# Idle products, high parts and turns placed elsewhere around the attention of a batch-looped vision block

## What was changed

Five things are changed. In all batches but the last, the two idle products of the second pass are left out, with one wait. The high parts of queries and keys are made on VectorE, just ahead of the low parts, rather than on ScalarE. The turn of step 3 comes after the exponentials of group 7 rather than of group 4. The first batch's queries and keys are moved by 24 DMAs for each of three head groups, each started when its own low part is there, rather than by 24 DMAs for all. In the last batch's second pass, 14 half units of the first pass have an idle product after each, and group 7 has four; the wait for mrow_in moves ahead of group 0, and a wait for mlate_in comes before the idle products in group 7.

```diff
+FILLED_LAST = 7
-FILLED_SCORES = (1, 1)
-FILLS_H = 1
+TURNS_AT = 7
@@ sync
-            def spread_all(bt):
-                sp.wait_ge(high_in, 3 * bt + 3)
-                sp.wait_ge(low_in, 3 * bt + 3)
-                for to, w, s, jh, n, src in pieces:
-                    ...
-                    sp.dma_start(to[at:at + HD, jh::2, :].bitcast(F32),
-                                 src[first:first + HD, :, :].bitcast(F32)).then_inc(qk_spread[2], 16)
-                ...
-            spread_all(0)
+            for g in range(QUADS):
+                spread_group(0, g)
@@ vector
-            def rest(bt, g):
-                dve.wait_ge(high_in, 3 * bt + g + 1)
+            def parts(bt, g):
+                dve.wait_ge(raw_full, 3 * bt + g + 1)
                 if not is_first(bt):
                     dve.wait_ge(qk_spread[g], 16 * 24 * bt)
+                nc.vector.tensor_copy(high[:, g, :], raw[:, g % 2, :]).then_inc(high_in, 1)
+                dve.wait_ge(high_in, 3 * bt + g + 1)
                 nc.vector.tensor_tensor(low[:, g, :], raw[:, g % 2, :], high[:, g, :].bitcast(F32),
                                         ALU.subtract).then_inc(low_in, 1)
@@ scalar
-            def high_part(bt, g):
-                ...
-                nc.scalar.activation(high[:, g, :], raw[:, g % 2, :], ACT.Copy).then_inc(high_in, 1)
                         if n % TILES == 0 and n > 0:
                             leave(n // TILES - 1)
-                            if nxt is not None and n == TILES:
-                                turns(nxt, 3)
-                        if bt is not None and n - 1 in QK_STEPS:
-                            high_part(bt, QK_STEPS[n - 1])
+                        if nxt is not None and n == TURNS_AT:
+                            turns(nxt, 3)
@@ tensor, attention
-                        if (n, s) == FILLED_SCORES and bt is not None:
-                            idle(1)
                     if n == H_AT and bt is not None:
                         pe.wait_ge(h_in, bt + 1)
                         transposes(h, hraw, hT_full)
-                        if not is_first(i):
-                            pe.wait_ge(osb_in, i * QUADS)
-                        idle(FILLS_H)
@@ tensor, last_attention
                         scores(k, s, raw[:, s, :]).then_inc(third_full, 1)
+                        if x > 1:
+                            idle(1, psM)
                         t = 2 * tp + s
+                        if n == FILLED_LAST:
+                            pe.wait_ge(mlate_in, LAST + 1)
+                            idle(1, psM)
                 pe.wait_ge(mrow_spread[0], 32 * BATCHES)
+                pe.wait_ge(mrow_in, LAST + 1)
                     if n in LATE_TAIL:
                         ...
+                    if n == FILLED_LAST:
+                        idle(2, psM)
                     if n:
                         weigh(n - 1)
```

More of the change, by code:

```diff
@@ L469, in spread_group @@
                                  src[first:first + HD, g, :].bitcast(F32)).then_inc(qk_spread[g], 16)
-            def spread_all(bt):
-                sp.wait_ge(high_in, 3 * bt + 3)
-                sp.wait_ge(low_in, 3 * bt + 3)
-                for to, w, s, jh, n, src in pieces:
-                    first, at = w * 64 + jh * 32 + s * HD, 64 * s + HD * n
-                    sp.dma_start(to[at:at + HD, jh::2, :].bitcast(F32),
-                                 src[first:first + HD, :, :].bitcast(F32)).then_inc(qk_spread[2], 16)
-                sp.wait_ge(qk_spread[2], 16 * 24)
-                sp.sem_inc(qk_spread[0], 16 * 24)
-                sp.sem_inc(qk_spread[1], 16 * 24)
             def spread_maxima(i, x):
@@ L744, in attention @@
                     transposed(bt)
-                    rest(bt, 0)
+                    parts(bt, 0)
                 dve.wait_ge(mlate_full, i + 1)
@@ L748, in attention @@
                 if bt is not None:
-                    rest(bt, 1)
-                    rest(bt, 2)
+                    parts(bt, 1)
+                    parts(bt, 2)
                 normalise(i, 0)
@@ L1013, in vector @@
             for g in range(QUADS):
-                rest(0, g)
+                parts(0, g)
             fraction(1, 3)
@@ L1064, in squares @@
                 last.then_inc(ss_in, 1)
-            def high_part(bt, g):
-                act.wait_ge(raw_full, 3 * bt + g + 1)
-                if not is_first(bt):
-                    act.wait_ge(qk_spread[g], 16 * 24 * bt)
-                nc.scalar.activation(high[:, g, :], raw[:, g % 2, :], ACT.Copy).then_inc(high_in, 1)
             def attention(i, bt, nxt):
@@ L1197, in scalar @@
             make(1, None, 1)
-            for g in range(QUADS):
-                high_part(0, g)
             turns(1, 3)
@@ L1226, in embed, with idle @@
                 last.then_inc(feat_free, 1)
-            def idle(count):
+            def idle(count, to=psO):
                 for _ in range(count):
-                    nc.tensor.matmul(psO[:, 0:D], ident, wp[:, 0, :], start=True, stop=True)
+                    nc.tensor.matmul(to[:, 0:D], ident, wp[:, 0, :], start=True, stop=True)
             def pair_free(i, u):
```

## The computation

```python
def _L0_attn_ref(x, w_qkv, b_qkv, w_proj, b_proj):   # x: 8 batches, 512 tokens, 192 wide, 12 heads of 16
    qkv = x @ w_qkv.T + b_qkv
    qkv = qkv.reshape(b, n, 3, h, d).transpose(2, 0, 3, 1, 4)
    q, k, v = (qkv[0], qkv[1], qkv[2])
    attn = jnp.einsum('bhnd,bhmd->bhnm', q, k) * d ** (-0.5)
    attn = jax.nn.softmax(attn, axis=-1)
    out = jnp.einsum('bhnm,bhmd->bhnd', attn, v)
    out = out.transpose(0, 2, 1, 3).reshape(b, n, c)
    return out @ w_proj.T + b_proj
...
h = _L0_tok_ref(x, freq_bands, W)                   # sin and cos features (6912) times W
h = _layernorm(h + _L0_attn_ref(h, ...), axis=-1)
h = _layernorm(h + _L0_ffn_ref(h, ...), axis=-1)    # top 2 of 8 experts, with a capacity
```

## Baseline

| what | before |
|---|---|
| time, median of 3 | 1387.79 us (1386.31 to 1389.84) |
| the profiled execution: its time, its span | 1386.3 us, 1384.5 us |
| busy: TensorE, VectorE, ScalarE, GpSimd | 95%, 67%, 58%, 21% of the span |
| mean granted clock of TensorE | 0.978 of full |
| chain that ended last, by engine | TensorE 85%, VectorE 5%, ScalarE 4%, issue 2% |
| ScalarE exponentials, L1099 | 168, 1044 ns each |
| idle products, L1231 | 124 matmul records, 326 ns each |
| high parts, L1071 (ScalarE); low parts, L578 (VectorE) | 24 of 605 ns; 24 of 692 ns |

### Its profile

One profiled execution on the slowest core, in us unless ns is written; L12 is line 12 of the kernel. 1 busy time (PEld: TensorE's weight loads), 2 busy tenths in 40 slices (PEclk: granted clock), 3 DMA queues, 4 the chain that ended last, 5 costly groups with the idle time before them and its releaser, 6 DMA issues.

```text
span 1384.5 us, 24505 instructions
## 1 busy us (share of the span) xinstructions
PE 1314.3 (95%) x8688; PEld 1106.5 (80%) x8688; DVE 924.3 (67%) x1623; ACT 798.7 (58%) x1199; POOL 291.4 (21%) x326
## 2 busy tenths in 40 slices
PE   6999999999999999999999999999979999999990
PEld 6998858885995788599579858955569999999990
DVE  7345656774885777488478747839856676677664
ACT  6644476457547645754764575443636666666653
POOL 0000000040021004002200400223163444443434
PEclk9999999999999999999999999999789999999995
DMA  7823002012101201110220111012116555545436
GB/s 272 225 34 54 18 21 51 20 48 49 47 10 60 50 22 46 48 47 6 62 51 23 46 46 35 4 40 62 59 47 195 116 117 122 114 79 104 64 42 193
DMA packets 84818, 95.11 MB, mean 69 GB/s; under 512 B 24061, under 2 KB 67765, under 8 KB 83722
## 3 DMA queue, kind: packets, MB, share of 16 engines
q1 hardware_dynamic: 66378, 76.20, 20.1%
q0 software_dynamic: 15584, 15.81, 7.2%
q10 hardware_dynamic: 2784, 2.18, 0.5%
HBM read 46.21 MB, written 28.85 MB: 54 GB/s over the span
## 4 chain that ended last, share of the span: by engine, by line
PE 85%; DVE 5%; ACT 4%; issue 2%; DMA 1%; SPq 1%; POOL 0%; POOLq 0%; ACTq 0%; DVEq 0%
PE tokacc L1223 41%; PE psG L1915 14%; PE side L1347 4%; PE pair L1316 4%; PE psY L1925 4%; PE pair L1362 3%; ACT pr L1099 2%; PE psY L1929 2%; PE tokacc L1289 2%; PE psT L1900 2%; PE pair L1250 2%; DVE mx L918 1%; PE pair L1304 1%; SPq L477 1%; PE side L1471 1%
## 5 line engine op out<-in xcount | busy, mean ns | idle before, releaser
L1223 PE MATMUL tokacc<-wk,early 128*128 128x192 f32 x3456 | 599.2, 331 | 10.5 <-ACT early L1045 10.5
L1223 PEld LDWEIGHTS tokacc<-wk,early 128*128 128x128 f32 x3456 | 562.7, 191 | 48.2 <-issue 36.6
L725 DVE TENSOR_REDUCE mx<-pair 128x2 f32<-128x1024 f32 x168 | 198.5, 1218 | 76.2 <-PE pair L1316 74.3
L1034 ACT ACTIVATE early<-early,fb 128x1024 int32<-128x1024 f32 x96 | 109.9, 1146 | 198.9 <-PE tokacc L1223 198.9
L1099 ACT ACTIVATE pr<-pair 128x1024 f32<-128x1024 f32 x168 | 162.0, 1044 | 51.4 <-PE pair L1362 51.3
L1915 PE MATMUL psG<-zz,w13h 128*128 128x256 f32 x960 | 168.8, 284 | 0.1
L2173 POOL DMA_INDIRECT token_sums<-ysb,zin x80 | 129.7, 1621 | 180.3 <-DVE ysb L2083 139.2
L534 DVE SCALAR_TENSOR_TENSOR early<-early,fb 128x1024 f32<-128x1024 f32 x96 | 122.8, 1279 | 29.8 <-ACT early L1034 28.3
L1915 PEld LDWEIGHTS psG<-zz,w13h 128*128 128x128 f32 x960 | 136.2, 189 | 0.3 <-issue 0.3
L1045 ACT ACTIVATE early<-early 128x1024 f32<-128x1024 f32 x112 | 113.6, 1014 | 27.6 <-DVE early L551 27.5
L1915 PE MATMUL psG<-zz,w13l 128*128 128x256 f32 x640 | 128.0, 282 | 0.0
(11 more groups left out here) (259 smaller groups left out, 1679.4 us busy)
## 6 DMA issues: line engine op xcount, KB each, us to landing
early<-in_x SPq DMA_DIRECT2D x16, 512.0 KB, 3.8
slot_rows<-pr SPq DMA_DIRECT2D x4, 1940.0 KB, 22.5
zin<-slot_rows SPq DMA_DIRECT2D x40, 194.0 KB, 2.5
early<-in_w SPq DMA_DIRECT2D x4, 1536.0 KB, 7.0
w13r<-in_w SPq DMA_DIRECT2D x4, 1536.0 KB, 7.2
wk<-in_wtok SPq DMA_DIRECT2D x9, 576.0 KB, 9.8
qx<-high SPq DMA_DIRECT2D x156, 32.0 KB, 2.0
kx<-high SPq DMA_DIRECT2D x156, 32.0 KB, 2.0
```

Of the source, the lines that this page charges most:

```text
L725: nc.vector.tensor_reduce(mx[x][:, t, k:k + n + 1:n], p[:, :, :], AX.X, ALU.max, negate=True).then_inc(left[place(i, unit(i, ("a", u)))[0] ...
L1034: nc.scalar.activation(feat[:, a, :].bitcast(I32), xt[:, c:c + 2, :].rearrange("p c n -> p (c n)"), ACT.Copy, scale=fb[:, f:f + 1]).then_i ...
L1223: last = nc.tensor.matmul(tokacc[:, t, 0:D], feat[:, slot % RING_F, m * SEQ + t * P:m * SEQ + (t + 1) * P], wk[:, kt, :], start=(slot == 0 ...
```

## Measured

The kernel now needs 0.53% less time.

The changed kernel takes 1381.19 us (median of 8, 1379.71 to 1384.02) against 1388.35 us before (median of 8); the ratio is 0.9947 with a 95% interval of 0.9934 to 0.9961. That is 7.2 us faster, where 16 us were forecast.

What follows compares the result with a forecast made beforehand. The prediction took ScalarE to bound a stretch of the middle batches' second pass, TensorE most of the remaining loop. Its terms summed to 18 us, taken as 16 us for gains turning into other waits: 1372 us, range 1364 to 1382.

Steps and rivals of the forecast that it cites:

- the relief of ScalarE: Middle batches' second pass: turn and two high parts leave ScalarE's full queue, 1.8 us saved in each of six batches.
- the last batch: Last batch's second pass: added idle products fill waits for VectorE, may hold the clock or cost issue time; 1 us gained.
- gains that turn into other waits: Whole kernel: allowance for gains partly lost to other waits, taking the 18 us sum down to 16 us.
- The middle idle products: Middle batches, ahead of ScalarE's full stretch: leaving out two idle products saves 0.4 us a batch, limited by VectorE's hTl.
- The seventh batch: Second pass of the seventh batch, which has no turn to move: 1.5 us saved.
- The first batch: First batch's first scores: DMAs by groups start about 3 us earlier, removing the 2.90 us wait; 2.9 us saved.
- The way named as the strongest to the other side: Second passes without idle products: clock halves, 3 us lost in each of seven batches, about 1393 us; slower: chance 0.05.

## Review

### Why the prediction was right in direction and wrong in size

The direction was right and the gain less than half of the forecast: 18 us were summed up and 16 us forecast, and the kernel gained 7.2 us, from 1388.35 to 1381.19 us. That is just inside the stated range of 1364 to 1382 us. The main cause is that two terms failed: the relief of ScalarE was worth about 7 us less than counted, because TensorE took over as the limit after 0.6 us a batch, and the last batch lost 5.0 us where it was to gain 1 us. The forecast had set 2 us aside for gains that turn into other waits.

**Relief of ScalarE in the middle batches: predicted 1.8 us a batch, measured 0.6 us.** The step that failed was to count the turn (1.16 us) and two high parts (0.60 us each) with nearly their full time because ScalarE was busy for 9.87 of 10 us. ScalarE was the limit there, but TensorE was close behind: with the three away, ScalarE waited 1.31 us in the same stretch for scores that stood behind TensorE's products of the third head group. When four of these products' six terms were left out, the changed kernel fell from 1381.19 to 1373.14 us (0.95 us a batch), while the same cut in the kernel before gave 0.0 to 0.1 us a batch. With the turn alone put back to its old place the changed kernel took 1381.25 us, no more than with it moved; with the high parts alone back on ScalarE it took 1384.47 us, 0.49 us a batch, all of it from the third high part. The gain of a relieved engine ended where the next one took over, and the right price was the distance to TensorE's own work. A hint of it could have been read before: in the neighbouring groups, which hold products as well, ScalarE was already waiting for TensorE, ahead of one group's exponentials and, though a high part stood in its queue, ahead of the next:

```profile
556.87 1.94 ACT L1099 ACTIVATE pr<-pair 128x1024 f32<-128x1024 f32 x2 [1.33 <-PE pair L1362]
...
558.69 0.60 ACT L1071 ACTIVATE high<-tokacc 128x512 fp32r<-128x512 f32 x1
...
560.13 1.94 ACT L1099 ACTIVATE pr<-pair 128x1024 f32<-128x1024 f32 x2 [0.84 <-PE pair L1362]
```

The Trainium skill (Perfetto Trace Analysis, Optimization Strategy) says to find, within a regime, the gaps of the engine in question and what blocks them; the trace agrees with that, since the 1.31 us gap names its blocker. The Trainium skill's rule for choosing that engine (Perfetto Trace Analysis, Identifying the Most-Contended Engine) is to optimize the one with the highest occupancy first. It puts no figure on the gain, and here the occupancy of 9.87 of 10 us was no measure of it: the relief was worth 0.6 us.

**The middle idle products: predicted 0.4 us a batch, and right in five of six.** The next queries' and keys' products began 5.43 us after the copy of h instead of 5.81 us, 0.38 us earlier, and now wait for VectorE's hTl as argued:

```profile
543.26 1.22 DVE L559 TENSOR_TENSOR hTl<-tokacc,hTh 96x1024 fp32r<-96x1024 f32 x1
...
544.56 0.30 PEld L1270 LDWEIGHTS tokacc<-hTh,wqh 97*128 97x128 f32 x2 [0.25 <-DVE hTl L559]
```

With the 0.6 us above this is the 0.98 to 1.00 us that five of the six middle batches gained. In the first of the six the products began no earlier (6.02 against 6.03 us after the copy), and that batch gained 0.55 us. The split between the two terms is read from these landmarks; the idle products were not put back alone. The kernel with the high parts back on ScalarE bounds it: it differs from the kernel before in these batches by the idle products and the turn's place, and was 0.50 us a batch shorter. The feared fall of the clock did not come: the granted clock of a whole second pass of 40 us is 1.00 without them.

**The seventh batch: predicted 1.5 us, measured 0.12 us.** It has no turn in its queue and makes no embedding products in its second pass, but the same products of queries and keys, and TensorE set its pace already: the cut of four terms gave it 0.9 us in the kernel before.

**The first batch: predicted 2.9 us, measured 4.65 us.** The mechanism was right and the size too small, for it left out the clock. Behind the wait of 2.90 us TensorE had run for 3.4 us at 1.2 GHz, which by estimate is 1.7 us of lost work; both went. With the 24 DMAs for all groups alone put back the wait returned with 2.87 us, a half clock of 6.8 us with it, and 1386.25 us. The Trainium skill (TensorE: Matmul & The Clock Gate, Why this matters for your kernels) warns of a clock that drops when TensorE stands idle in mid-kernel; this trace agrees, with the 2.9 us wait.

**The last batch: predicted a gain of 1 us, measured a loss of 5.0 us.** The step that failed was that the added products would fill waits for VectorE. Only part of them did: a half unit (0.4 us) and its reduction (0.6 to 0.7 us) leave a few tenths of a microsecond, the product takes 0.52 us, and the scores of the next group stand in the same queue, so ScalarE's exponentials came later. From the last batch's first values to the start of its fifth group's scores the changed kernel lost 4.3 us (39.67 to 43.99 us), and 1.0 us more up to group 8, round the four products of group 7. In the kernel before, without the products, VectorE's reduction held TensorE only briefly between two half units:

```profile
972.69 1.09 PE L1430 MATMUL tokacc<-kx,qx 48*128 48x512 f32 x2 [0.19 <-DVE mx L918]
```

The wait for mrow_in, moved ahead of the first group in the same stretch, has no part in the 4.3 us: with it the first group's scores start 25.66 us after the first values, without it 25.67 us. The products did hold the clock: the 6.8 us at half of it are gone. What that was worth can be estimated from three traces without the products, the kernel before, the same with four terms of the third head group's products left out, and the changed kernel without the 18 products: with 6.8, 10.2 and 13.7 us at half clock in the second pass, the fifth group's scores start at 39.67, 40.52 and 41.56 us. That is about 1 us for each further 3.4 us of half clock, so some 2 us for the 6.8 us, and the products, which came to 43.99 us, cost about three times as much. Without the 18 products the kernel took 1376.98 us, 4.2 us faster. What stays open: even then the last batch needs 98.77 us up to the experts against 96.52 us in the kernel before. Of these 2.3 us, 1.9 us are lost between the second and the fifth group, where its half clock lasted 13.7 us instead of 6.8 us. No run shows what sets the length of a fall.

The way named as the strongest to the other side, a clock that falls in each middle batch once the idle products are gone, did not occur: the second passes kept 1.00.

### What to carry to other kernels

An engine that is busy for nearly all of a stretch may still be only just the limit: before counting what leaves its queue in full, add up the work that the next engine must do in the same loop step, and cap the gain at the difference. A filler that holds the clock has to be priced by what stands behind it in its own queue; 18 products at about half a microsecond cost more than the half clock that they prevented. And a wait that is long enough to drop the clock can be worth more than its length when it is removed: 4.65 us for one of 2.90 us here.

### What the runs showed of the hardware that was not expected

TensorE's clock fell in the last batch although TensorE was hardly ever idle: in the five microseconds ahead of the fall at 975.6 us (kernel before) and of that at 962.4 us (idle products left out) no gap between its records is longer than 0.2 us, and 4.51 of 5.00 us stand as busy from 970 to 975 us. With an idle product behind each half unit the same stretch kept 1.00. The middle second passes have longer gaps, of 0.3 to 0.4 us (9.03 us busy from 560 to 570 us in the kernel before), and kept 1.00 with and without idle products. So the busy time of TensorE as the trace models it did not tell which stretch would lose the clock.

How long a fall lasted differed although the wait ahead of it was nearly the same: 3.4 us in the kernel before and 6.8 us in the changed one with the first transfers together again, at waits of 2.90 and 2.87 us. It seems to differ between executions of one kernel too: over 19 executions of the kernel before the mean granted clock lay between 0.974 and 0.981, and the slowest of them (1393.29 us) had the lowest, while those under 1387 us had 0.978 or more. So a difference of a microsecond or two between two single traces may be no more than this.
